# Row groups of 125 instead of 112, three code rows instead of sixteen label rows, and two accumulating matmuls of 129 and 128 columns

**Trace summary.** How to read it: one execution, slowest core, us unless ns; L and a number is a source line. 1 busy time by engine, 2 the same in 40 slices (tenths; PEclk the granted TensorE clock), 3 DMA queues, 4 the chain that set the end, 5 groups by cost and what they waited for, 6 DMA issues and landing times.

```text
span 232.7 us, 5509 instructions; the slowest of 8 cores (221.0 to 232.7 us)
## 1 busy us (share of the span) xinstructions
PE 191.2 (82%) x2015; PEld 152.6 (66%) x2015; DVE 192.5 (83%) x542; ACT 154.7 (66%) x313; POOL 100.6 (43%) x119
## 2 busy tenths in 40 slices
PE   0946993899999969999969669985997879999950
PEld 0312572788897857688858557773885767897640
DVE  3539899889989999699999795996899999767960
ACT  2009697789707958399869566791985968997110
POOL 8106672589873087346655341272442713000100
PEclk9995799599997997999999997997999999999755
DMA  6999999999999999999999999999999998300010
GB/s 137 279 310 331 324 323 320 307 305 279 342 261 350 301 310 303 276 260 325 292 277 311 253 288 303 251 311 295 262 302 299 285 308 284 154 36 3 0 56 7
DMA packets 8401, 59.46 MB, mean 256 GB/s; under 512 B 1604, under 2 KB 1861, under 8 KB 3748
## 3 DMA queue, kind: packets, MB, share of 16 engines
q0 software_dynamic: 5888, 41.89, 61.1%
q1 hardware_dynamic: 2482, 17.18, 23.7%
HBM read 64.24 MB, written 0.33 MB: 277 GB/s over the span
## 4 chain that ended last, share of the span: by engine, by line
PE 41%; DMA 37%; DVE 9%; issue 5%; POOL 1%; SPq 1%; ACT 1%; POOLq 0%; ACTq 0%
DMA raw<-adj_rows,half_index 27%; PE psum L486 15%; DMA ring<-at_own 10%; PE psum L470 7%; PE psum L385 7%; PE psum L494 4%; PE psum L374 3%; DVE masked_own L733 2%; DVE stats L716 2%; PE psum L545 1%; PE psum L551 1%; PE psum L543 1%; PE psum L400 1%; PE psum L411 1%; SPq L342 1%
## 5 line engine op out<-in xcount | busy, mean ns | idle before, releaser
L629 ACT ACTIVATE masked<-psum,minus_one 125x448 fp8e4<-125x448 f32 x160 | 93.1, 633 | 29.1 <-PE psum L470 28.6
L486 PE MATMUL psum<-first,masked 125*128 125x257 f16 x640 | 101.8, 283 | 0.1
L836 DVE SCALAR_TENSOR_TENSOR junk<-raw 128x1250 fp8e4<-128x1250 f32 x64 | 93.9, 1482 | 1.1 <-DMA raw<-adj_rows,half_index 1.0
L470 PE MATMUL psum<-moving,raw 128*128 128x112 bf16 (+1 forms) x640 | 59.6, 217 | 16.8 <-DMA raw<-adj_rows,half_index 13.9
L470 PEld LDWEIGHTS psum<-moving,raw 128*128 128x128 bf16 (+1 forms) x640 | 48.0, 103 | 26.8 <-DMA raw<-adj_rows,half_index 16.5
L486 PEld LDWEIGHTS psum<-first,masked 125*128 125x128 fp8e4 x640 | 57.3, 102 | 6.3 <-ACT masked L629 0.3
L1076 POOL DMA_INDIRECT raw<-adj_rows,half_index x32 | 36.0, 1125 | 39.1 <-PE psum L470 25.6
L385 PE MATMUL psum<-first,masked_own 125*128 125x128 f16 (+1 forms) x400 | 31.5, 234 | 1.3 <-POOL first L1052 1.3
L385 PEld LDWEIGHTS psum<-first,masked_own 125*128 125x128 fp8e4 x400 | 27.2, 106 | 6.1 <-issue 2.7
L1092 POOL TENSOR_TENSOR second<-wide,second 112x128 f16<-112x128 f32 x16 | 11.3, 707 | 41.7 <-ACT second L645 39.8
L374 PE MATMUL psum<-raw 96*128 96x512 bf16 (+1 forms) x80 | 20.3, 345 | 5.2 <-DVE masked_own L733 4.9
(11 more groups left out here) (140 smaller groups left out, 199.0 us busy)
## 6 DMA issues: line engine op xcount, KB each, us to landing
ring<-at_own SPq DMA_DIRECT2D x5, 1562.5 KB, 23.4
raw<-at_own SPq DMA_DIRECT2D x2, 1562.5 KB, 29.0
x_all<-x_nodes SPq DMA_DIRECT2D x4, 640.0 KB, 19.8
at_keep<-at_own SPq DMA_DIRECT2D x1, 1562.5 KB, 13.8
raw<-y_t SPq DMA_DIRECT2D x1, 625.0 KB, 5.9
raw<-adj_rows,half_index POOLq DMA_INDIRECT x32, 19.6
x<-h_own SPq DMA_DIRECT2D x1, 320.0 KB, 39.6
ring<-y_nodes SPq DMA_DIRECT2D x1, 320.0 KB, 12.2
```

The costliest lines, as they stand in the source:

```text
L470: last = nc.tensor.matmul(bank_of("group", n)[0:m, b * G:(b + 1) * G], raw16[:, g % SLOTS, j * ROWS:j * ROWS + m], moving[:, g % 2, :], st ...
L486: last = nc.tensor.matmul(sum_ps[g % 2][:, 0:SUM], masked[0:ROWS, n % MASKED, b * G:b * G + P], first[0:ROWS, j, :], start=j == 0, stop=j ...
L629: nc.scalar.activation(masked[0:ROWS, n % MASKED, 0:GROUP], bank_of("group", n)[0:ROWS, 0:GROUP], ACT.Relu, bias=minus_one[0:ROWS], satura ...
L836: nc.vector.scalar_tensor_tensor(out=junk[:, k % 2 * PART:(k % 2 + 1) * PART], in0=entries, scalar=1.0, in1=entries, op0=ALU.is_equal, op1 ...
```

**Timings so far.**

- time, median of 3 runs: 232.82 us
- profiled execution: 234.45 us, span 232.7 us (slowest core; the others 221.0 to 232.2)
- PE (TensorE matmuls) busy: 191.2 us, 82%
- DVE (VectorE) busy: 192.5 us, 83%
- ACT (ScalarE) busy: 154.7 us, 66%
- POOL (GpSimd) busy: 100.6 us, 43%
- moved by DMA: 59.46 MB, mean 256 GB/s
- chain that ended last: PE 41%, DMA 37%, DVE 9% of the span

**Computes.**

```python
h = relu(layernorm(x))
m = adj_or_A * (y @ y.T)                    # the adjacency, where both classes agree
m = m / max(sum(abs(m), axis=1), 1e-12)
x = x + 0.9 * (m @ h) + 0.1 * h0
h = relu(layernorm(x))
x = x + relu(concat([h, adj @ h]) @ weight + bias)
```

**Patch.** A listed group has 125 rows, and there are 15 of them (4 from the first part of the list, 11 from the second) instead of 16 of 112. The first four groups hold the first 475 places; the rest is dealt out evenly over the eleven later groups. The sixteen class rows under each gathered group are replaced by three code rows (k, k squared, 1) that are made once on the chip by small matmuls and copied once into rows 125 to 127 of each slot; the moving matrix has 2k, -1, -k squared in their place, so that the product is the adjacency minus the squared difference of the class numbers, and the rectifying needs no bias. The gathers thus fetch at most 125 rows each, none for classes. The class numbers are listed with the indices, so the matmul and the vector steps that spread the list go. In the sums, one matmul of 257 columns becomes two, of 129 (high half and the one) and 128 (low half), into the same 129 columns of PSUM, and one of two vector steps that added the halves goes.

```diff
-    G = P - C
-
-    PARTS = ((OWN_TILES, 15, 4), (15, TILES, 12))
+    CODES = 3
+    G = P - CODES
+    assert C <= 16
+
+    PARTS = ((OWN_TILES, 15, 4), (15, TILES, 11))
+    LISTED_FROM = (OWN_TILES, 12)
+    CUT = 475
+    WIDEST = max(n for _, _, n in PARTS)
...
+    CODES_AT = 96
+    BEYOND = CODES_AT + CODES
+    ZEROS = 64
+    LAID = 4
+    CODED_BANKS = (0, 2, 6, 0, 2)
+    CODED = N // len(CODED_BANKS)
...
+                    if c == HOMES.index("slot1"):
+                        sp.wait_ge(coded, len(CODED_BANKS))
+                        for k in range(SLOTS):
+                            sp.dma_start(raw[G:P, k, :], raw[CODES_AT:BEYOND, SLOTS - 1, :]).then_inc(code_in, 16)
...
+                def make_codes(r):
+
+                    if r >= 3:
+                        pe.wait_ge(coded, r - 2)
+                    for a in range(2):
+                        last = nc.tensor.matmul(bank(CODED_BANKS[r] + a)[0:BEYOND, 0:CODED // 2], code_weights[0:LABEL_ROWS, :],
+                                                yt[0:LABEL_ROWS, r * CODED + a * CODED // 2:r * CODED + (a + 1) * CODED // 2],
+                                                start=True, stop=True)
+                    last.then_inc(codes_made, 1)
+
+                def number_part(k):
+
+                    for t in range(*PARTS[k][:2]):
+                        last = nc.tensor.matmul(number_ps[0:ROWS, t - OWN_TILES:t - OWN_TILES + 1],
+                                                yt[0:LABEL_ROWS, t * ROWS:(t + 1) * ROWS],
+                                                code_weights[0:LABEL_ROWS, CODES_AT:CODES_AT + 1], start=True, stop=True)
+                    last.then_inc(numbered, 1)
...
-                    for t in range(hi - OWN_TILES):
-                        last = nc.tensor.matmul(list_ps[0:G, at:at + 2 * n], row_hot[0:ROWS, t, :],
+                    for t in range(LISTED_FROM[k] - OWN_TILES, hi - OWN_TILES):
+                        last = nc.tensor.matmul(list_ps[0:G, at:at + 3 * n], row_hot[0:ROWS, t, :],
                                                 column_hot[0:ROWS, t, :, 0:n],
-                                                start=t == 0, stop=t == hi - OWN_TILES - 1)
+                                                start=t == LISTED_FROM[k] - OWN_TILES, stop=t == hi - OWN_TILES - 1)
                     last.then_inc(gathered_list, 1)
-
-                def spread_part(k):
-
-                    n = PARTS[k][2]
-                    at = 2 * sum(m for _, _, m in PARTS[:k])
-                    pe.wait_ge(templates_ready, 1)
-                    pe.wait_ge(list_copied, k + 1)
-                    nc.tensor.matmul(spread_ps[:, at:at + 2 * n], laid, entries_of[:, at:at + 2 * n],
-                                     start=True, stop=True).then_inc(list_spread, 1)
...
+                    if n == 0:
+                        pe.wait_ge(code_in, 16 * SLOTS)
...
-                        last = nc.tensor.matmul(sum_ps[g % 2][:, 0:SUM], masked[0:ROWS, n % MASKED, b * G:b * G + P],
-                                                first[0:ROWS, j, :], start=j == 0, stop=j == TILES - 1)
+                        for width, cols in ((F + 1, slice(F, SUM)), (F, slice(0, F))):
+                            last = nc.tensor.matmul(sum_ps[g % 2][:, 0:width], masked[0:ROWS, n % MASKED, b * G:b * G + P],
+                                                    first[0:ROWS, j, cols], start=j == 0 and width > F,
+                                                    stop=j == TILES - 1 and width == F)
...
+                for r, at in enumerate(CODED_BANKS):
+
+                    act.wait_ge(codes_made, r + 1)
+                    nc.scalar.activation(
+                        raw[CODES_AT:BEYOND, SLOTS - 1, r * CODED:(r + 1) * CODED].rearrange("p (a n) -> p a n", a=2),
+                        psum[CODES_AT:BEYOND, at * BANK:(at + 2) * BANK].rearrange("p (a n) -> p a n", a=2)[:, :, 0:CODED // 2],
+                        ACT.Copy).then_inc(coded, 1)
...
-                    act.wait_ge(node_in[g % NODE_SLOTS], 16 * (g // NODE_SLOTS + 1))
-                    places = template[0:G, g % 2, :].rearrange("p (a j r) -> p a j r", j=8, r=4)[:, 0:4:3, :, 0]
-                    given = nodes[g % NODE_SLOTS][0:G, Y_AT:Y_AT + C].rearrange("p (a j) -> p a j", j=8)
-                    nc.scalar.activation(places, given, ACT.Copy).then_inc(labels_placed, 1)
+                    act.wait_ge(codes_ready, part_of(g) + 1)
+                    nc.scalar.activation(template[0:G, g % 2, G:P], codes_of[0:G, g, :],
+                                         ACT.Copy).then_inc(labels_placed, 1)
...
-                                         ACT.Relu, bias=minus_one[0:ROWS], saturate=False).then_inc(masked_ready, 1)
+                                         ACT.Relu, saturate=False).then_inc(masked_ready, 1)
...
+                    width = from_cols.stop - from_cols.start
+                    a0, a, b = (place[0:ROWS, i, from_cols] for i in range(3))
+                    each, base = (G, 0) if k == 0 else (n, CUT)
+                    row, group = (b, a) if k == 0 else (a, b)
...
+                    if k == 0:
+                        numbers_of = kept[0:ROWS, :, :]
+                        nc.vector.scalar_tensor_tensor(out=numbers_of, in0=pos_ps[0:ROWS, cols].unsqueeze(1).to_broadcast([ROWS, 3, width]),
+                                                       scalar=CUT - 0.5, in1=value[0:ROWS, :, cols], op0=ALU.is_lt, op1=ALU.mult)
+                    else:
+                        numbers_of = value[0:ROWS, :, from_cols]
+                        early = slice(0, from_cols.start)
+                        nc.vector.scalar_tensor_tensor(out=place[0:ROWS, 0, early], in0=pos_ps[0:ROWS, early], scalar=CUT - 0.5,
+                                                       in1=need[0:ROWS, early], op0=ALU.is_gt, op1=ALU.mult,
+                                                       accum_out=bad[0:ROWS, 4:5])
...
+                    for i in range(3):
+                        nc.vector.tensor_tensor(column_hot[0:ROWS, from_cols, i, 0:n], column[0:ROWS, from_cols, 0:n],
+                                                numbers_of[:, i, :].unsqueeze(2).to_broadcast([ROWS, width, n]), ALU.mult)
+                    nc.vector.tensor_tensor(row_hot[0:ROWS, from_cols, :], row.unsqueeze(2).to_broadcast([ROWS, width, G]),
+                                            rows_g[0:ROWS, 0:G].unsqueeze(1).to_broadcast([ROWS, width, G]),
                                             ALU.is_equal, saturate=False).then_inc(hot_ready, 1)
...
-                def spread_list_part(k):
-
-                    n = PARTS[k][2]
-                    at = sum(m for _, _, m in PARTS[:k])
-                    v.wait_ge(list_spread, k + 1)
-                    link(nc.vector.tensor_scalar(spread_list[:, at:at + n], spread_ps[:, 2 * at:2 * at + n], float(ROWS), float(N),
-                                                 ALU.mult, ALU.add))
-                    link(nc.vector.tensor_tensor(spread_list[:, at:at + n], spread_list[:, at:at + n],
-                                                 spread_ps[:, 2 * at + n:2 * at + 2 * n], ALU.add))
                     for h in range(HALVES):
-                        last = nc.vector.tensor_scalar(half_index[:, h, at:at + n], spread_list[:, at:at + n], float(HALVES),
+                        last = nc.vector.tensor_scalar(half_index[0:G, h, at:at + n], listed[0:G, at:at + n], float(HALVES),
                                                        float(h), ALU.mult, ALU.add)
                     last.then_inc(list_ready, 1)
+                    label = entries_of[0:G, 3 * at + 2 * n:3 * at + 3 * n]
+                    nc.vector.tensor_scalar(codes_of[0:G, at:at + n, 0], label, 2.0, None, ALU.mult)
+                    nc.vector.scalar_tensor_tensor(out=codes_of[0:G, at:at + n, 2], in0=label, scalar=-1.0, in1=label,
+                                                   op0=ALU.mult, op1=ALU.mult).then_inc(codes_ready, 1)
...
-                    entries = raw[:, g % SLOTS, i * PART:(i + 1) * PART]
-                    nc.vector.scalar_tensor_tensor(out=junk[:, k % 2 * PART:(k % 2 + 1) * PART], in0=entries, scalar=1.0, in1=entries,
-                                                   op0=ALU.is_equal, op1=ALU.is_equal, accum_out=fit[:, k:k + 1],
+                    entries = raw[0:G, g % SLOTS, i * PART:(i + 1) * PART]
+                    nc.vector.scalar_tensor_tensor(out=junk[0:G, k % 2 * PART:(k % 2 + 1) * PART], in0=entries, scalar=1.0, in1=entries,
+                                                   op0=ALU.is_equal, op1=ALU.is_equal, accum_out=fit[0:G, k:k + 1],
...
-                    link(nc.vector.scalar_tensor_tensor(out=x1[0:G, s, :], in0=sums[0:G, 0:F], scalar=norm[0:G, 0:1],
-                                                        in1=x1[0:G, s, :], op0=ALU.mult, op1=ALU.add))
```

(106 more changed lines are left out.)

86 lines of the change are left out of this document (37 added, 49 removed).

**Outcome.** New time over old: 1.551, so slower.

The changed kernel took 364.12 us (median of 10 runs, 358.38 to 373.06) against 232.6 us for the kernel before, a ratio of 1.551 with a 95% interval of 1.539 to 1.563. The prediction was 216 us.

The account below looks back on a forecast made before the run. The prediction took DMA transfers to set the pace from 50 to about 198 us. From 232.8 us it took 17.5 for class rows and 3 for the tail and added 4 for costs: 216 us, range 206 to 227.

Parts of the forecast that it names:

- the price of a transfer: Listed-stage gathers: removed bytes priced at this stage's rate, about 292 GB/s (281 to 354), all on the path.
- The 17.5 us of class rows: Gathers: class rows leave all 32, 16 rows of 10,000 bytes each, 5.12 MB, saving 17.5 us.
- 15% slower than TensorE in each group: Listed groups: a tile's transfer takes about 9.2 us against TensorE's 7.9, so DMA still leads with 15% to spare.
- TensorE's group of four turns and its sums: TensorE, listed groups: the repeating group goes from 0.65 to 0.71 us, a tile from about 7.3 to 7.9 us.
- the rival: TensorE sums: second load per pair not hidden, a pair costs 185 ns, end 15 us later at 247 us; slower 0.04.
- ScalarE's rectify: ScalarE, listed groups: each rectify goes from 0.54 to 0.60 us, some 7.7 us a tile.
- VectorE's check: VectorE, listed groups: each check stays 1.48 us, 60 instead of 64; some 8.0 us a tile.
- The shorter tail: End of kernel: evenly filled groups shorten the time PE trails the last transfer, 16 us before, by 3 us.
- making the code rows: Start of kernel: ScalarE's five copies of codes add perhaps 2 us.
- a less full DMA stage: Transfer stage: DMA less perfectly full than before, adding 2 to 3 us.

**Why the prediction was wrong.**

The prediction was 216 us, from 17.5 us of transfers saved; the kernel took 364.12 us, against 232.6 before. (The differences below are taken from 359.9 and 230.8 us, as said with the result.)

**The main cause, absent from the prediction: transfers of 125 partitions.** The change makes every gather 125 rows instead of 128 (112 for node rows), and also loads two pieces of the core's own block into 125 partitions instead of 128. With the gathers told to fetch 128 rows, of which the last three are skipped, the changed kernel took 249.23 us, 111 us less. With the two loads cut into 112 and 13 partitions as well it took 232.57 us, level with the kernel before to 0.7%. So about 111 us of the loss lie in the gathers and 17 us in the loads; with the two loads alone put back to 128 partitions the kernel took 345.41 us, about 15 us less. The converse holds: the kernel before, with its adjacency gathers of 125 instead of 128 rows (the three rows left out and their places set to zero once), took 330.79 us, 100 us more. The step that failed is the price of a transfer: the prediction put it at bytes over the rate of the old transfers, 292 GB/s, and took that rate as a property of the stage. It changes with the number of rows: between 130 and 180 us the eight cores moved 286 to 328 GB/s where adjacency gathers had 128 rows, 208 to 221 with 120, and 150 to 193 with 125, each time with a DMA share of 0.91 to 1.02. A busy share near 1 does not say that the engines work at their best rate.

For the loads, the trace shows 5 of 16 engines at work (a DMA share of 0.31 between 45 and 50 us, with five packets under way). The Trainium skill, "DMA: Bandwidth & Descriptors", section "Why a DMA increments its semaphore by 16 and not by 1", says that a transfer runs on the largest number of engines up to 16 that divides its slowest dimension; for 125 that is 5, and the trace of the loads agrees. For the gathers the same rule, which would give 15 engines for 120 rows, was tried in the kernel before: with its adjacency gathers of 120 rows, 222 to 245 us was expected and 281.3 us measured, so it does not explain them.

What the gathers show instead is that each packet of 10,000 bytes takes longer: in the mean 485 ns at 128 rows, 692 at 120 and 833 at 125, on core 0 of the kernel before and its two variants. At 125 rows some 8,800 packets of 4 bytes are added, but they took 3% of the queue's packet time. Why a packet takes longer stays open; no run changed which engine serves which partition. The Trainium skill, "DMA: Bandwidth & Descriptors", section "The descriptor swizzle", says that in a transfer of 128 partitions each engine writes through one port of SBUF of its own. If other row counts break that arrangement, engines would meet at the ports; this is only argued, and no run here shows it.

**The 17.5 us of class rows: the wrong size by a factor of five.** The prediction took 16 class rows out of each of 32 gathers, 5.12 MB. The kernel before already skips them from the fourth group on, by the bound on the index, since they stay in their slots. On one core the gather queue moved 96 packets of 10,000 bytes fewer, and its bytes fell from 42.01 to 41.10 MB, 0.91 MB, which is 3 us at 300 GB/s. This alone would have turned the forecast into "about the same": the line of the diff with `skipping(g >= SLOTS, ...)` was there to be read, and the bytes on the page say it too. The gather queue had 41.89 MB on the page before; its core fetched 1,735 rows of nodes (23,588 bytes each, adjacency and node row together), 40.93 MB, and 5.12 MB of class rows do not fit in the rest, while 0.96 MB do.

**The transfers were not the sole limit.** The prediction had them 15% slower than TensorE in each group. With both repairs they ran at 320 to 328 GB/s and not at 292, and TensorE was busy 47.4 to 50 of the 50 us from 130 to 180 us: the two are about level. From its first turn to its last the listed stage got 10.8 us shorter in the mean of the eight cores, more than 3 us of bytes explain. That its rate is higher than before may come from the node gathers, which went from 112 to 128 rows; no run changed them alone.

**The sizes of the engines' terms were right.** TensorE's group of four turns and its sums was put at 0.71 us and took 0.68 (0.65 before), with twice the matmuls and loads; the rival, that the second load of each pair would show and cost 15 us, did not come true. ScalarE's rectify was put at 0.60 us and took 0.589; VectorE's check was put at 1.48 us and took 1.485. The shorter tail was put at 3 us: from the last gathered row to the end of the last sum it took 10.9 us before and 8.2 with both repairs, in the mean of the eight cores.

**The cost at the start was too small.** The prediction allowed 2 us for making the code rows, and 2 to 3 for a less full DMA stage. With gathers of 128 rows and the loads cut in two, the first listed group starts turning 0.7 to 15.5 us later than before, 9.7 in the mean of the eight cores, and this eats nearly all of the 10.8 us by which the listed stage got shorter. In the own stage of core 0 VectorE waits 11.5 us for the class masks, 3.9 more than before, and 10.6 us for chunks of the own block, 7.0 more than before. How much of this is the code rows' work and how much the cut loads and the gathers' own wait for the copies was not separated.

**What to carry to other kernels.**

Before transfers are priced by bytes, look at the number of partitions that they span: if a change moves it off 128, the old rate need not hold for the new transfer (here 120 and 125 rows were tried in gathers, and 125 in loads). Rows that are not wanted can be left in the count and given an index beyond the bound; here that was worth about 111 us and moved the same data. And before removed bytes are counted as a gain, check against the queue's bytes on the page that they were being moved at all.

**What was not expected of the hardware.**

- Gathers of 10,000-byte rows over 128, 120 and 125 partitions in the same kernel: 230.8, 281.3 and 330.8 us; in the mean 485, 692 and 833 ns for a packet. 120 rows cost half of what 125 do.
- The node gathers had 112 rows before. Their packets of two rows (7,176 bytes) took medians of 392 to 452 ns over the eight cores; with gathers of 128 rows, at least three of them skipped, the 7,048-byte packets took 268 on every core. The 10,000-byte packets beside them went from 386 to 505 ns to 376. The kernels differ in more than this, so it is an observation and not a measured price.
- Rows skipped by the bound on the index appear among packets of 4 bytes with a median of 9 ns (14 in the run with gathers of 120).
- The profile's "HBM read" does not follow the bytes moved: it reads 64.24 MB on each of the eight cores before, whose gather queues moved 40.24 to 43.02 MB.
